# Two x loads of the second half issued before the FFN stage of the first half, in a layernorm + attention + FFN kernel

### What is the reference?

```
def reference(x, w_qkv, w_out, w_gate, w_up, w_down):
    xn = _layernorm(x)                       # x: (8, 4096, 1024) f32
    # attention: 16 heads of 64, causal sliding window of 256
    q, k, v = split(xn @ w_qkv); q = q * 64 ** -0.5
    attn = softmax(where(mask, q @ k.T, neg)) @ v
    a = attn @ w_out
    # FFN, hidden 3072, weights int32 in -127..127, scaled by 1/127
    h = silu(xn @ wg.T) * (xn @ wu.T)
    f = h @ wd.T
    return x + a + f
```

### Which lines change?

The first two x loads of the second half (tiles 16 and 17) are issued by SyncE right after the first half's attention stage in program order, ahead of the first half's y stores, and no longer where the second half begins. Their buffers, 1 and 2, are not used in the FFN stages. The load of tile 18 stays at the start of tile 16.

```
     for H in range(2):
         _half[0] = H
         load_attn_weights()
-        dma_x(H * HALF_T)
-        dma_x(H * HALF_T + 1)
+        if H == 0:
+            dma_x(0)
+            dma_x(1)
         ln_block(H * HALF_T)
         ln_xpose(H * HALF_T)
         for ti in range(HALF_T):
             phase_a_tile(H * HALF_T + ti)
+        if H == 0:
+            dma_x(HALF_T)
+            dma_x(HALF_T + 1)
         for hh in range(2):
             load_ffn_weights(hh)
             phase_b(hh, last=(hh == 1))
```

### What does the profiler show before the change?

How to read it: one execution, slowest core, us unless ns; L and a number is a source line. 1 busy time by engine, 2 the same in 40 slices (tenths; PEclk the granted TensorE clock), 3 DMA queues, 4 the chain that set the end, 5 groups by cost and what they waited for, 6 DMA issues and landing times.

```text
span 2475.0 us, 39438 instructions; the slowest of 8 cores (2458.5 to 2475.0 us)
## 1 busy us (share of the span) xinstructions
PE 2163.5 (87%) x16400; PEld 1186.6 (48%) x16400; DVE 934.2 (38%) x2115; ACT 815.6 (33%) x1988; POOL 488.3 (20%) x660
## 2 busy tenths in 40 slices
PE   2999999999499995999939999999994999959999
PEld 1556556565144441444425555555551444414444
DVE  1555555554222221232315555555542222212222
ACT  1544554544212110121215554545541211201121
POOL 1423433432400002000004323333333000020000
PEclk9787787788599996999967787787785999979999
DMA  9000000000630008100190000000007200090001
GB/s 163 10 19 18 10 19 19 10 19 2 103 51 1 1 1 132 47 34 35 33 172 10 19 18 13 15 18 18 10 1 117 37 1 1 1 153 35 34 26 43
DMA packets 30418, 90.75 MB, mean 37 GB/s; under 512 B 3488, under 2 KB 3616, under 8 KB 30240
## 3 DMA queue, kind: packets, MB, share of 16 engines
q0 software_dynamic: 20736, 54.54, 14.1%
q1 hardware_dynamic: 9504, 33.69, 3.9%
HBM read 125.96 MB, written 16.78 MB: 58 GB/s over the span
## 4 chain that ended last, share of the span: by engine, by line
PE 67%; DMA 11%; ACT 10%; DVE 8%; POOL 2%; issue 2%; another core or an unknown queue 0%; ACTq 0%; POOLq 0%
PE P L516 13%; PE P L476 13%; PE P L469 13%; PE P L394 9%; ACT eprobs L264 9%; PE P L439 6%; DMA wd_sb<-wd 6%; PE P L419 4%; DMA wq_sb<-wq 4%; DVE negmax L258 4%; PE P L285 3%; DVE probsT L299 2%; PE P L310 2%; PE P L501 2%; DMA wu_sb<-wu 2%
## 5 line engine op out<-in xcount | busy, mean ns | idle before, releaser
L469 PE MATMUL P<-wg_sb,xnfm 128*128 128x512 bf16 x1536 | 594.2, 387 | 96.6 <-DMA wg_sb<-wg 96.6
L476 PE MATMUL P<-wu_sb,xnfm 128*128 128x512 bf16 x1536 | 593.6, 386 | 29.2 <-DMA wu_sb<-wu 29.2
L277 POOL TENSOR_TENSOR mprobs<-eprobs,recip 128x384 bf16<-128x384 bf16 x512 | 411.9, 826 | 842.2 <-DVE recip L270 842.2
L487 DVE TENSOR_SCALAR usb<-P 128x512 bf16<-128x512 f32 x192 | 132.8, 692 | 830.4 <-PE P L476 830.4
L483 ACT ACTIVATE gsb<-P 128x512 bf16<-128x512 f32 x192 | 114.6, 597 | 976.3 <-PE P L469 976.3
L516 PE MATMUL P<-wd_sb,hfm 128*128 128x512 bf16 x1536 | 362.7, 379 | 4.4 <-DMA wd_sb<-wd 4.4
L264 ACT ACTIVATE eprobs<-P,negmax 128x384 bf16<-128x384 f32 x512 | 292.6, 576 | 200.5 <-DVE negmax L258 192.4
L469 PEld LDWEIGHTS P<-wg_sb,xnfm 128*128 128x128 bf16 x1536 | 151.8, 99 | 289.7 <-DMA wg_sb<-wg 109.4
L394 PE MATMUL P<-xnfm,wq_sb 128*128 128x128 bf16 x4096 | 239.3, 221 | 46.0 <-DMA wq_sb<-wq 45.0
L258 DVE TENSOR_REDUCE negmax<-P 128x1 f32<-128x384 f32 x512 | 258.5, 546 | 23.1 <-PE P L249 23.1
L394 PEld LDWEIGHTS P<-xnfm,wq_sb 128*128 128x128 bf16 x4096 | 236.1, 99 | 54.1 <-DMA wq_sb<-wq 33.7
(11 more groups left out here) (47 smaller groups left out, 1570.0 us busy)
## 6 DMA issues: line engine op xcount, KB each, us to landing
xbuf<-x SPq DMA_DIRECT2D x32, 512.0 KB, 3.5
y<-yout SPq DMA_DIRECT2D x32, 512.0 KB, 2.6
wq_sb<-wq POOLq DMA_DIRECT2D x16, 768.0 KB, 29.6
wg_sb<-wg POOLq DMA_DIRECT2D x32, 384.0 KB, 21.6
wu_sb<-wu POOLq DMA_DIRECT2D x32, 384.0 KB, 23.6
wd_sb<-wd POOLq DMA_DIRECT2D x48, 256.0 KB, 43.3
wo_sb<-wo POOLq DMA_DIRECT2D x16, 256.0 KB, 49.7
mk_sb<-masks SPq DMA_DIRECT2D x1, 96.0 KB, 3.8
```

The source lines that it names most:

```text
L277: add("g", (lambda pj, ea, rb: lambda e: e.tensor_tensor(out=mprobs[:, pj, :], in0=ea, in1=rb, op=ALU.mult))(pj, ea, rb), reads=(f"ep{pj}" ...
L469: add("t", (lambda d, nb, ti, gb: lambda e: e.matmul(P[gb][:, :], xnfm[:, d, ti * 128:(ti + 1) * 128], wg_sb[:, d, nb * 512:(nb + 1) * 512 ...
L476: add("t", (lambda d, nb, ti, ub: lambda e: e.matmul(P[ub][:, :], xnfm[:, d, ti * 128:(ti + 1) * 128], wu_sb[:, d, nb * 512:(nb + 1) * 512 ...
```

### How fast was the old version?

| | us |
|---|---|
| timed, median of 2 executions | 2630.73 (2560.51 to 2700.95) |
| profiled execution | 2476.52 |
| span of its slowest core | 2475.0 |
| spans of the 8 cores | 2458.5 to 2475.0 |
| PE busy (share of the span) | 2163.5 (87%) |
| DVE busy | 934.2 (38%) |
| ACT busy | 815.6 (33%) |
| POOL busy | 488.3 (20%) |
| mean granted clock, core 5 | 0.853 |

### Faster or slower?

New time over old: 0.9979, so close to no change.

| | before | changed |
|---|---|---|
| timed, median (lowest to highest) | 2481.07 us (2474.56 to 2704.26), 35 executions | 2475.28 us (2471.44 to 2739.31), 36 executions |
| ratio, 95% interval | | 0.9979 (0.9973 to 0.9986) |
| span of the slowest core in the profiled execution | 2475.0 us | 2475.5 us |
| mean of the 8 core spans in it | 2469.5 us | 2466.0 us |

In some executions the cores of one die get a lower clock and the program takes 2549 to 2739 us; the ratio leaves them out, and the 2630.73 us known before the change was the median of two executions of that kind.

A forecast was written before the change was run, and what follows sets the result against it. At the seam between the halves TensorE waits for wq with the DMA engines full; less contention gives 4 us. The lower timed execution, 2560.5 us, less 4 us gives 2556 us, range 2470 to 2650 us.

The forecast's parts named there:

- Likeliest is a time near the lower of them less 4 us: Whole program: timed executions before lay at 2560.5 and 2701 us; the lower less 4 us gives 2556 us.
- Layernorm ready 19 us sooner is worth nothing: Seam between the halves: the 23.3 us wait for x goes, but lies under TensorE's wait for wq.
- I take 4 us: Last wq group at the seam lands earlier with less DMA contention; 2475 becomes about 2471 us, -0.16%.
- The upper estimate: Seam, bytes shared fairly: without 1.05 MB the last wq group lands at most 1.05 MB / 193 GB/s = 5.4 us earlier.
- The lower estimate, 2.9 us: Seam, by queue: q1 took 8.4% of 120 us for 3.67 MB, so two x loads weigh 2.9 us.
- The way to the other side: QKV work after the seam: longer TensorE idle, 13 us at clock 0.50 instead of 0.81, adds 8 us, net +4 us.

### Why was the prediction right about the gain and wrong about the time?

The forecast time was 2556 us, out of 2630.73 us before. Taken together these say 2.8% faster, which the same text contradicted: it argued for 4 us, 0.16%, and gave 0.93 to a change within 2%. The change brought 0.21% (ratio 0.9979, 0.9973 to 0.9986).

**The step that failed: "Likeliest is a time near the lower of them less 4 us".** It took the lower of two timed executions (2560.5 and 2701 us) as the level of the changed kernel, though the profiled execution, from which the 4 us were worked out, had taken 2476.52 us. Over 35 executions the median before was 2481.07 us, over 36 after it 2475.28 us. The profiled execution less 4 us, 2472.5 us, would have been within 3 us. The measured time lies near the lower end of the stated range, 2470 to 2650 us, which was drawn for the scatter and says nothing for the mechanism.

**The main cause of the gain** is that two 512 KB reads of x are no longer made from HBM while the 12.6 MB of f32 QKV weights are read that TensorE waits for at the seam. The wait for the second group of wq ended 41.5 us after the last down projection before, and 38.2 us after (mean of 8 cores). With the loads early but two further loads of that size from HBM put in their place it ended after 41.35 us. On another chip the stretch was 41.0 us before, 37.5 us with the change, 40.5 us with the two loads from HBM put back, and 37.7 us with transfers of the same size from SBUF to SBUF.

**Layernorm ready 19 us sooner is worth nothing: right, and shown.** It was ready 20 us sooner and TensorE waited for wq instead. With layernorm held back by 22.8 us of added ScalarE work the ratio stayed 0.9979.

**The size, "I take 4 us": right within the measurement, but partly by luck, as a value between two estimates that both used a wrong price.** The stretch shrank by 3.3 us on one chip and 3.5 us on another; the timed gain of the slowest core is 3.5 to 6.7 us. The upper estimate, 1.05 MB / 193 GB/s = 5.4 us, divided bytes read by a rate of bytes written. The weights are cast from f32 to bf16 on the way, so HBM was read at (2 x 6.86 + 3 x 0.52) MB / 50 us = 306 GB/s, and 1.05 MB / 306 GB/s = 3.4 us is close to what was measured. The Trainium skill's page "HBM Reference", section "Specifications (TRN2)", gives about 358 GB/s as a core's share when both cores of a pair stream. The 306 GB/s here are 15% under that, and the 308 GB/s after the change, nearly the same, fit a limit on the reading side.

The lower estimate, 2.9 us, took the x loads' share of the DMA engines' time as their price (in the 50 us at the seam the share of the queue of x and y fell from 14.9% to 8.7%, 3.1 us). That the number came out near is luck: two transfers from SBUF to SBUF put in the place of the loads brought that queue to 12.3% of the engines' time, where loads from HBM brought it to 14.0%, and lengthened the stretch by 0.2 us, where loads from HBM did by 3.0 us. The Trainium skill's page "DMA: Bandwidth & Descriptors", section "Where 436 GB/s comes from", says that for transfers between HBM and SBUF the HBM side binds, and between SBUF and SBUF the fabric. The runs agree with the first half (added reads from HBM cost 3.0 us, added transfers from SBUF 0.2 us); none of them shows the second.

**The way to the other side, a longer time at the 0.50 clock behind a longer idle, priced at 8 us, did not come.** TensorE stood for 37.3 us in all where it had stood for 40.4 us (slowest cores), the granted clock of the 13 us behind the wait was 0.82 (0.83 before, mean of 8 cores), and the 124 matmuls took 9.2 us (9.1 before).

**What stays open.** The slowest core gained more (5.2 us) than the cores on average at the seam (3.3 us); the interval reaches down to 3.5 us, and no run tells whether there is more. With the third x load early too the stretch fell by another 1.4 us, but the ratio, 0.9983 (0.9971 to 0.9995), does not show it. Two loads more than the kernel before had lengthened the stretch by only 1.0 us each, and no run says why that is less than the 1.65 us of the two loads taken out. Whether the limit on reading lies in HBM itself or on the core's own way from it, and whether the x reads delay their own core's weights or another core's, was not tried.

### What carries over to other kernels?

A load that is moved out of a stretch in which the engines wait for a larger transfer from HBM was worth here its bytes at the rate at which HBM was read, or a little less (1.0 to 1.65 us per 512 KB load, against 0.52 MB / 306 GB/s = 1.7 us); the earlier start of the work behind it, 20 us here, disappeared in the longer wait. Where a transfer casts on the way, the profile's MB and GB/s count the written bytes: work out the read bytes before you divide. And when timed executions scatter by 5%, forecast the change as a ratio, and take the level from the execution on whose profile the argument rests.

### What did the runs show of the hardware?

A full DMA share is not proof that the core's DMA engines are what limits a transfer. Two extra 512 KB transfers from SBUF to SBUF in a stretch where the share stood at about 1.0 let the weights land as early as without them (37.7 against 37.5 us), while two of the same size from HBM cost 3.0 us (40.5 us). The same 8.39 MB of weights even took less of the DMA engines' time with the SBUF transfers beside them, 49.4 us instead of 51.6 us (the queue's share of the 70 us around the seam, mean of 8 cores). So the busy time that the profile shows for the DMA engines included room that appeared only when the added work did not read HBM.
